# A four-layer residual kernel on 8 cores: layer-0 weights gathered ahead of the vectors, and the orders of all engines laid out anew

## The chip, the cores and the metric

The kernel runs on 8 cores of one Trainium2 chip. Each core computes 4 of the 32 batch rows by the same program, and the cores exchange nothing. The metric is the device time in microseconds of the slowest core, as the median of several executions. A profile of one execution gives a timeline of every engine of every core: PE (TensorE, with its weight loads PEld), DVE (VectorE), ACT (ScalarE), POOL (GpSimd) and the DMA queue of SP (SyncE).

## The reference

For every batch row (128 positions, 512 channels, float32) four layers follow one another, each added to its input:

```python
# layer 0: a linear layer whose weights are chosen by the row's id
x = x + einsum('bnh,boh->bno', x, weight[id7]) + bias[id7][:, None, :]
# layer 1: an adapter chosen by another id, with a layer norm of hidden + adapted
h = relu(einsum('bsh,bha->bsa', x, W1[id8]) + b1[id8])
y = x + einsum('bsa,bah->bsh', h, W2[id8]) + b2[id8]
x = x + layernorm(y) * gamma[id8] + beta[id8]
# layer 2: gates over causal decaying sums
ctx    = causal_ema(x, tau_ctx)
gated  = x * sigmoid([x, ctx] @ Wg.T + bg)
mod    = 0.5 + sigmoid(gelu(x @ Wn1.T + bn1) @ Wn2.T + bn2)          # 32 columns
traces = [causal_ema(gated * mod[d], tau_d) for d in range(32)]
temporal = sum_d softmax(blend)[d] * traces[d]
gate   = sigmoid(temporal @ Wtemp.T + btemp)
soma   = gelu(x @ Wsoma.T + bsoma)
x = x + layernorm((soma * gate) @ Wout.T) * gamma + beta
# layer 3: a Laplacian with reflecting edges and a logistic term
x = x + zX * lap_x(x) + zY * lap_y(x) + zR * x * (1 - x)
```

## The kernel before

The kernel is written with a block for each engine, and semaphores between them. In each block small functions are defined (one step of one batch row or pair of rows each), and below them stands a list of calls written out by hand: the order in which that engine does its steps. An engine runs its list strictly in order, so a step that waits holds up all behind it. Nothing reorders the lists at run time.

Rows are numbered 0 to 3, pairs of rows 0 and 1. The steps that the text speaks of:

- SP loads with plain DMAs, in the order of its list: `ids`, `x(b)` (256 KB each), `wn1` (256 KB), `xT(2)` and `xT(3)` (x of rows 2 and 3, already turned, 256 KB each), and the layer-2 matrices Wg in two halves, Wtemp, Wsoma, Wout (1 MB each, `load_matrix`, L275). The first half of Wg waits until the first half of row 0's layer-0 weights has landed, the second until row 0's adapter weights have.
- ACT's queue loads the vectors' ids, the constants (`load_consts`, 46 KB, L509) and `blend` (64 KB, L512).
- POOL gathers by indirect DMA: the vectors (biases, gammas, betas; `gather_vectors`, L313), the layer-0 weights of row b in two halves of 512 KB (`gather_w0(b, half)`, L322), the adapter weights (`gather_w1(b)`, L330). Rows 2 and 3 reuse the buffers of rows 0 and 1, so their gathers wait until PE has done with these.
- PE: `warm_up(4)` (four transposes of the identity, whose result nobody reads, L1579), `x_turn(b)` (rows 0 and 1 turned), `blend_turn`, `spread_ln(n)`, `l0_bias(b)`, `l1_bias(b)` (a gathered vector spread to 128 partitions by a matmul, L1330), `l0(b, half)` (layer 0, L1365), `x1_turn(b)`, `hidden(b)` (L1380), `adapter(b)` (L1385), `x2_turn(b)`, then layer 2: `mod_hidden`, `gate_ctx`, `gate_x`, `soma_part`, `chunk_weights`, `state`, `spread_states`, `tn_turn`, `gate_part`, `project`, and `lap` and `laplacian`.
- DVE: `table_rows` (the rows that POOL gathers), `exponents` (a chain of 17 small steps from the constants), `blend_shifted`, `vector_lo` (the low part of the vectors, L871), `blend_softmax`, `decays`, then `x1_row(b)`, `y_row(b)` with its statistics, `x2_row(b)`, and the low parts of the weights (`lo_part`, `vj_lo_part`).
- ACT: `logs`, `vector_hi` (the high part of the vectors, L520), `x_turned(b)` (copies of the turned x, L532), `exps`, `copy_ln(n)`, the high parts of the weights (`hi_part`, `vj_hi_part`), and layer 2's tanh and gelu.

Each matmul of layer 2 with a float32 weight is made of high and low parts, hence the many copies. Two waits matter at the start: every matmul with the vectors waits for `vector_lo`, and `l0(b, half)` waits for its turned x and its half of the weights:

```python
def spread_ln(n):
    if n == 0:
        pe.wait_ge(S["pick_made"], 1)
        pe.wait_ge(S["vec_lo"], 1)
...
def l0(b, half):
    ...
    pe.wait_ge(S[f"w0_loaded_{b % 2}_{half}"], 16 * (b // 2 + 1))
```

## Time and profile before

| | |
|---|---|
| median of 3 runs | 154.23 us (153.91 to 154.71) |
| the profiled execution's own time | 155.22 us |
| its span, on core 1, the slowest | 153.4 us |
| spans of the eight cores | 148.9 to 153.4 us |
| PE busy | 141.0 us, 92% of the span |
| DVE, ACT, POOL busy | 110.5, 68.7, 71.6 us |
| moved by DMA | 14.82 MB, nearly all of it in the first 55 us |

The span runs from the first to the last instruction of a core. The time is longer by what lies around it, 1.8 us here. A line of a timeline below gives the start, the duration, the engine, the line of the kernel, the operation, what it writes and reads, the count of instructions merged, and in brackets how long the engine had been idle and what ended that.

### The profile page before, as it was taken

The numbers are of one execution on the slowest core, as the hardware profiler recorded it, in microseconds if no ns is written. First come the engines' busy times: TensorE is split into PE (matmuls) and PEld (weight loads), VectorE is DVE, ScalarE is ACT, GpSimd is POOL, SyncE is SP. The second block draws the span as 40 slices with busy tenths as digits, with TensorE's granted clock in tenths as the row PEclk, the third lists the DMA queues.
The fourth block names the chain that finished last, engine by engine and source line by source line (L and its number), as shares of the span: only waits on it lengthen the run. The fifth ranks groups of instructions, "written<-read, shape, count | busy, mean of one in ns | idle before, by whom it ended". The sixth has DMA issues, their size and how long they took to land. (4 is left out here: it accounts for less than half of the span.)

```text
span 153.4 us, 2375 instructions; the slowest of 8 cores (148.9 to 153.4 us)
## 1 busy us (share of the span) xinstructions
PE 141.0 (92%) x840; PEld 110.4 (72%) x840; DVE 110.5 (72%) x223; ACT 68.7 (45%) x140; POOL 71.6 (47%) x91
## 2 busy tenths in 40 slices
PE   5795899999999999998998999999999979999890
PEld 5594544655479898977996968799998555996540
DVE  1175918379999999999735818592678984888973
ACT  3047935349794894505600343551232234157230
POOL 5476126841220595315899980179583413070020
PEclk9999689999999999999999999999999999999999
DMA  1979999995348840000000000000000000001103
GB/s 38 226 228 311 342 261 345 328 347 167 128 154 226 324 137 2 0 4 0 0 0 0 4 0 2 0 0 4 0 0 0 4 0 0 0 0 64 72 7 137
DMA packets 6286, 14.82 MB, mean 97 GB/s; under 512 B 706, under 2 KB 706, under 8 KB 6274
## 3 DMA queue, kind: packets, MB, share of 16 engines
q1 hardware_dynamic: 4226, 8.13, 17.0%
q0 software_dynamic: 1776, 6.43, 12.8%
q8 instruction: 7, 0.11, 0.3%
q10 hardware_dynamic: 272, 0.11, 0.3%
q14 instruction: 5, 0.04, 0.1%
HBM read 13.62 MB, written 1.05 MB: 96 GB/s over the span
## 5 line engine op out<-in xcount | busy, mean ns | idle before, releaser
L1321 PE MATMUL bank<-x2h,wg_r 128*128 128x256 f32 x192 | 24.2, 283 | 0.2 <-DVE x2h L1004 0.2
L1321 PEld LDWEIGHTS bank<-x2h,wg_r 128*128 128x128 f32 x192 | 23.5, 188 | 0.5 <-DVE x2h L1004 0.3
L425 POOL TENSOR_TENSOR work<-work 128x448 f32<-128x448 f32 (+6 forms) x28 | 20.9, 746 | 5.5 <-DVE work L1055 3.1
L1055 DVE TENSOR_TENSOR work<-bank,work 128x512 f32<-128x512 f32 (+7 forms) x32 | 13.1, 449 | 8.1 <-POOL work L425 4.8
L1365 PE MATMUL bank<-w_land,work 128*128 128x512 f32 x32 | 16.1, 637 | 0.0
L1066 DVE TENSOR_TENSOR w_land<-bank,blend_n 128x512 f32<-128x512 f32 x16 | 10.6, 684 | 4.2 <-PE bank L1505 4.2
L1321 PE MATMUL bank<-x2h,wsoma_r 128*128 128x256 f32 x96 | 12.4, 284 | 0.0
L1321 PE MATMUL bank<-th,wtemp_r 128*128 128x256 f32 x96 | 12.1, 283 | 0.2 <-ACT work L625 0.2
L1314 PEld LDWEIGHTS bank<-ident,work 128*128 128x128 f32 x56 | 7.1, 152 | 7.2 <-issue 3.2
L1541 PE MATMUL bank<-wout_r,x2h 128*128 128x512 f32 x48 | 12.1, 401 | 0.2 <-DVE x2h L1088 0.2
L1321 PEld LDWEIGHTS bank<-th,wtemp_r 128*128 128x128 f32 x96 | 11.8, 188 | 0.3 <-issue 0.2
L1321 PEld LDWEIGHTS bank<-x2h,wsoma_r 128*128 128x128 f32 x96 | 11.7, 188 | 0.0
L1579 PE MATMUL bank<-ident 128*128 128x128 f32 x44 | 10.0, 399 | 1.7 <-POOL ident L336 1.7
L1314 PE MATMUL bank<-ident,work 128*128 128x128 f32 x56 | 9.6, 299 | 1.8 <-DMA work<-in_x 1.1
L322 POOL DMA_INDIRECT w_land<-in_w_rows,rows_t x8 | 7.7, 958 | 7.2 <-PE bank L1365 5.7
L1541 PEld LDWEIGHTS bank<-wout_r,x2h 128*128 128x128 f32 x48 | 8.8, 188 | 3.0 <-DVE x2h L1088 1.0
L1365 PEld LDWEIGHTS bank<-w_land,work 128*128 128x128 f32 x32 | 6.2, 208 | 6.2 <-issue 6.2
L407 POOL TENSOR_TENSOR work<-decay,work 128x512 f32<-128x512 f32 x4 | 5.4, 1348 | 11.2 <-ACT work L597 11.0
L1579 PEld LDWEIGHTS bank<-ident 128*128 128x128 f32 x44 | 8.2, 212 | 2.1 <-POOL ident L336 1.7
L1474 PE MATMUL bank<-ms,vj 128*128 128x256 f32 (+7 forms) x64 | 9.6, 272 | 0.0
L397 POOL TENSOR_TENSOR wtemp_r<-w_land,wtemp_r 128x512 fp32r<-128x512 f32 x4 | 5.7, 1416 | 8.3 <-ACT wtemp_r L538 8.3
L1474 PEld LDWEIGHTS bank<-ms,vj 128*128 128x128 f32 x64 | 8.4, 191 | 0.9 <-issue 0.8
(187 smaller groups left out, 284.1 us busy)
## 6 DMA issues: line engine op xcount, KB each, us to landing
work<-in_L_cond_Wg SPq DMA_DIRECT2D x2, 1024.0 KB
work<-in_x SPq DMA_DIRECT2D x4, 256.0 KB, 6.0
w_land<-in_L_cond_Wtemp SPq DMA_DIRECT2D x1, 1024.0 KB, 5.3
work<-in_L_cond_Wsoma SPq DMA_DIRECT2D x1, 1024.0 KB, 6.7
w_land<-in_L_cond_Wout SPq DMA_DIRECT2D x1, 1024.0 KB
work<-in_xT SPq DMA_DIRECT2D x2, 256.0 KB
out<-w_land SPq DMA_DIRECT2D x2, 256.0 KB, 2.0
out<-work SPq DMA_DIRECT2D x2, 256.0 KB, 2.1
```

The costliest lines, as they stand in the source:

```text
L322: g_.indirect_dma_start(W0_AT[b][:, half * HALF:(half + 1) * HALF], None, (w0_rows_0, w0_rows_1)[half], bass.IndirectOffsetOnAxis(ap=rows_ ...
L397: g_.tensor_tensor(parts[:, 1, a], raw[:, a], parts[:, 0, a].bitcast(f32), ALU.subtract).then_inc(lo_made[n], 1)
L407: g_.tensor_tensor(amat.rearrange("p (k d) -> p k d", d=D), decay[:, :, :], mn[:, b].unsqueeze(1).to_broadcast([P, NK, D]), ALU.mult).then ...
L425: g_.tensor_tensor(dst, dst, src, ALU.add).then_inc(S["acc_ready"], 1)
L1055: ins = v_.tensor_tensor(dst, src, g_q[p][:, 2 * half:2 * half + 2, :, 0:width], ALU.mult)
L1066: v_.tensor_tensor(u[:, s_], RING[k % 2][:, :], blend_n[:, :], ALU.mult).then_inc(S["u_ready"], 1)
L1314: ins = nc.tensor.transpose(dst[:, a * P:(a + 1) * P], src[:, a * P:(a + 1) * P], ident[:, :])
L1321: ins = mm(dst, weight[:, w_part, first_block + a, o * P:(o + 1) * P], act[:, x_part, a], start=(not onto and a + w_part + x_part == 0), s ...
L1365: ins = mm(ROWS[b % 2][:, :], xT[:, b, a], W0_AT[b][:, a * C:(a + 1) * C], start=(a + b == 0), stop=(a == CC - 1), skip_group_check=True)
L1474: ins = mm(RING[n % 2][:, at_:at_ + 2 * width], vj[:, j, a * P:(a + 1) * P], ms[:, :, 0:width], start=True, stop=True)
L1541: ins = mm(OUTS[r][:, :], weight, act, start=first, stop=last, skip_group_check=True)
L1579: nc.tensor.transpose(HALVES[1][:, part % CC * P:(part % CC + 1) * P], ident[:, :], ident[:, :])
```

## The change

No step is added or taken out, and no function is altered: only the lists of calls are written in another order, on all five engines. The core of the diff:

```diff
             load_x(0)
-            load_wn1()
             load_x(1)
             load_x(2)
+            load_matrix(WG_CTX)
             load_xT(2)
-            load_matrix(WG_CTX)
             load_xT(3)
+            load_wn1()
+            load_x(3)
             load_matrix(WG_X)
-            load_x(3)
...
+            gather_w0(0, 0)
             gather_vectors()
-            gather_w0(0, 0)
             gather_w0(0, 1)
+            gather_w0(1, 1)
             gather_w0(1, 0)
-            gather_w0(1, 1)
             gather_w1(0)
             gather_w1(1)
-            mask_spread()
+            gather_w0(2, 1)
             gather_w0(2, 0)
-            gather_w0(2, 1)
+            gather_w0(3, 0)
             x1_plus_beta(0)
-            make_rows_mat()
-            gather_w0(3, 0)
             gather_w0(3, 1)
             x1_plus_beta(1)
+            gather_w1(2)
             rstd1(0)
-            gather_w1(2)
+            make_rows_mat()
+            mask_spread()
             rstd1(1)
...
             load_vector_ids()
+            load_blend()
             load_consts()
+            logs()
             pick_copy()
-            load_blend()
-            logs()
-            vector_hi()
             x_turned(0)
             x_turned(1)
+            vector_hi()
             exps()
             copy_ln(0)
             copy_ln(1)
...
             soma_gelu(1, 1)
+            load_sqrt()
             sg_hi(0, 0)
...
+            ids_broadcast()
             warm_up(4)
             warm_up(4)
             warm_up(4)
-            ids_broadcast()
             warm_up(4)
-            x_turn(0)
+            blend_turn()
             warm_up(4)
             warm_up(4)
             warm_up(4)
+            x_turn(0)
             x_turn(1)
-            blend_turn()
-            warm_up(4)
-            warm_up(4)
-            spread_ln(0)
-            l0_bias(1)
-            spread_ln(1)
             warm_up(4)
             l0(0, 0)
             l0_bias(0)
+            spread_ln(0)
+            spread_ln(1)
+            l0(0, 1)
+            l0_bias(1)
             blend_rows()
-            l0(0, 1)
+            spread_ln(2)
             l0(1, 0)
             x1_turn(0)
             l0(1, 1)
             hidden(0)
             l1_bias(0)
-            spread_ln(2)
             spread_ln(3)
             x1_turn(1)
             adapter(0)
             l1_bias(1)
+            warm_up(4)
             spread_ln(4)
+            l0_bias(2)
+            hidden(1)
+            warm_up(4)
             spread_ln(5)
-            hidden(1)
-            l0_bias(2)
+            warm_up(4)
             adapter(1)
+            x2_turn(0)
             l0(2, 0)
-            x2_turn(0)
+            l0(2, 1)
             spread_ln(6)
             spread_ln(7)
             l0_bias(3)
-            l0(2, 1)
             l0(3, 0)
+            x1_turn(2)
             x2_turn(1)
             l0(3, 1)
-            x1_turn(2)
+            hidden(2)
+            spread_ln(8)
             l1_bias(2)
-            spread_ln(8)
             mod_hidden(0)
             gate_ctx(0, 0)
-            hidden(2)
-            warm_up(4)
             mod(0)
...
-            project(0, 0)
             state(2, 0)
             state(2, 1)
             g_turn(3)
             state(2, 2)
             state(2, 3)
+            project(0, 0)
             project(0, 1)
...
+            project(2, 0)
             lap(1)
-            project(2, 0)
```

The lists of DVE and of the rest of ACT and POOL are reordered in the same manner. On DVE `table_rows`, `exponents`, `blend_shifted`, `vector_lo`, `blend_softmax` and `decays` keep their order at the front; `vj_lo_part(1)` and `(2)` move from ahead of `x1_row(1)` to behind `x2_row(0)` and into `y_row(1)`'s steps, and `low_rows` moves from the front to behind `ctx_sums(0, 1)`.

## Rows read from the trace of the kernel before

**Rows 1.** The cores: span from first to last instruction, mean granted TensorE clock

```profile
core 1: 153.4 us, clock 0.988
core 2: 148.9 us, clock 0.993
...
core 4: 150.9 us, clock 1.000
```

**Rows 2.** Timeline of PE, core 1: start, duration, line, operation, count [idle before]

```profile
15.88 0.93 PE L1330 MATMUL bank<-vec_r,pick_r 64*128 64x512 f32 x3 [2.01 <-issue]
...
17.65 3.12 PE L1365 MATMUL bank<-w_land,work 128*128 128x512 f32 x4
...
27.20 1.05 PE L1380 MATMUL bank<-work,w_land 128*128 128x128 f32 x8
...
34.00 1.88 PE L1365 MATMUL bank<-w_land,work 128*128 128x512 f32 x4
```

**Rows 3.** Timeline of PE, core 2

```profile
15.83 3.60 PE L1365 MATMUL bank<-w_land,work 128*128 128x512 f32 x8
...
22.56 1.13 PE L1380 MATMUL bank<-work,w_land 128*128 128x128 f32 x8 [0.98 <-DMA w_land<-in_w_rows,rows_t]
```

**Rows 4.** Timeline of PE, core 4

```profile
14.75 0.94 PE L1330 MATMUL bank<-vec_r,pick_r 64*128 64x512 f32 x3 [1.67 <-issue]
...
24.43 1.05 PE L1380 MATMUL bank<-work,w_land 128*128 128x128 f32 x8
```

**Rows 5.** Timeline of DVE, core 4

```profile
13.97 0.68 DVE L871 TENSOR_TENSOR vec_r<-vec_raw,vec_r 32x512 fp32r<-32x512 f32 x1
```

**Rows 6.** Timeline of ACT, core 4

```profile
7.86 0.23 ACT L687 ACTIVATE prep<-consts_t 128x34 f32<-128x34 f32 x1 [4.31 <-DMA consts_t<-in_consts]
...
11.64 0.63 ACT L520 ACTIVATE vec_r<-vec_raw 64x512 fp32r<-64x512 f32 x1 [1.75 <-DMA vec_raw<-in_vec_rows,vec_row]
```

**Rows 7.** Stretch, core 1: busy per engine, granted clock, DMA share, GB/s

```profile
15.00:20.00 5.00, 4.12 (x10) 2.40 (x11) 3.85 (x12) 4.93 (x12) 0.72 (x2) 0.67 1.02 348
```

**Rows 8.** Timeline of POOL, core 5: the gathers' issues

```profile
5.70 1.13 POOL L313 DMA_INDIRECT vec_raw<-in_vec_rows,vec_row  x1 [2.40 <-DVE vec_row L867]
7.10 1.08 POOL L322 DMA_INDIRECT w_land<-in_w_rows,rows_t  x1 [0.27 <-issue]
...
10.88 0.94 POOL L322 DMA_INDIRECT w_land<-in_w_rows,rows_t  x1 [0.27 <-issue]
...
18.18 0.94 POOL L322 DMA_INDIRECT w_land<-in_w_rows,rows_t  x1 [1.48 <-PE bank L1365]
```

**Rows 9.** DMA issues, core 5, issued 7.10, 10.88, 12.57, 12.99, 18.18: us to landing

```profile
w_land<-in_w_rows,rows_t POOLq DMA_INDIRECT x1, 5.4
...
w_land<-in_w_rows,rows_t POOLq DMA_INDIRECT x1, 7.0
...
work<-in_L_cond_Wg SPq DMA_DIRECT2D x1, 1024.0 KB, 17.1
work<-in_xT SPq DMA_DIRECT2D x1, 256.0 KB, 18.7
...
w_land<-in_w_rows,rows_t POOLq DMA_INDIRECT x1, 13.0
```

**Rows 10.** The page: costliest groups, mean ns of one transpose's weight load

```profile
L1314 PEld LDWEIGHTS bank<-ident,work 128*128 128x128 f32 x56 | 7.1, 152 | 7.2 <-issue 3.2
```

**Rows 11.** DMA queues, core 5, 9 to 16 us: packets, MB, share

```profile
q0 software_dynamic: 501, 1.84, 85.9%
q1 hardware_dynamic: 1, 0.00, 0.1%
```

**Rows 12.** Timeline of ACT, core 1, late part

```profile
114.69 0.84 ACT L648 ACTIVATE w_land<-bank,consts_t 128x256 f32<-128x256 f32 x2 [2.33 <-PE bank L1321]
...
139.88 1.28 ACT L666 ACT_TABLE_LOAD   x1
```

More of the change, by code:

```diff
@@ L727, in _ @@
             copy_ln(1)
-            mod_weights()
+            x1_turned(0)
             vj_hi_part(0)
             vj_hi_part(1)
-            x1_turned(0)
+            copy_ln(2)
+            relu(0)
             vj_hi_part(2)
-            relu(0)
-            copy_ln(2)
             copy_ln(3)
             x1_turned(1)
+            relu(1)
             vj_hi_part(3)
-            relu(1)
             copy_ln(4)
+            vj_hi_part(4)
+            x2_hi(0)
+            hi_part(WG_CTX, 0)
             copy_ln(5)
-            hi_part(WG_CTX, 0)
@@ L742, in _ @@
-            x2_hi(0)
-            vj_hi_part(4)
+            x2_turned(0)
+            hi_part(WG_CTX, 1)
+            copy_ln(6)
+            mod_weights()
+            hi_part(WG_CTX, 2)
+            x2_hi(1)
+            x1_turned(2)
             vj_hi_part(5)
-            hi_part(WG_CTX, 1)
-            hi_part(WG_CTX, 2)
-            x2_turned(0)
+            x2_turned(1)
             hi_part(WG_CTX, 3)
-            x2_hi(1)
-            copy_ln(6)
-            x2_turned(1)
+            mod_gelu(0)
@@ L752, in _ @@
+            relu(2)
+            hi_part(WG_X, 0)
+            hi_part(WG_X, 1)
+            hi_part(WG_X, 2)
+            hi_part(WG_X, 3)
+            hi_part(TEMP, 0)
+            hi_part(TEMP, 1)
+            hi_part(TEMP, 2)
             vj_hi_part(6)
-            x1_turned(2)
+            mod_tanh(0)
+            x1_turned(3)
+            mod_scaled(0)
+            copy_ln(7)
             vj_hi_part(7)
-            hi_part(WG_X, 0)
-            copy_ln(7)
-            hi_part(WG_X, 1)
-            mod_gelu(0)
@@ L774, in _ @@
             hi_part(SOMA, 3)
-            wg_tanh(0, 0)
-            hi_part(TEMP, 3)
             hi_part(OUT, 1)
-            wg_tanh(0, 1)
+            copy_ln(8)
+            hi_part(OUT, 2)
             relu(3)
             mod_rows(0)
-            hi_part(OUT, 2)
+            wg_tanh(0, 1)
             copy_ln(9)
+            soma_gelu(0, 0)
             x2_hi(2)
@@ L785, in _ @@
             x2_turned(2)
-            soma_gelu(0, 0)
             x2_hi(3)
+            hi_part(TEMP, 3)
             soma_gelu(0, 1)
+            amat_hi(0)
             x2_turned(3)
-            amat_hi(0)
-            amat_hi(1)
             g_hi(1)
             mod_gelu(1)
-            wg_tanh(1, 0)
+            amat_hi(1)
             tn_copy(0)
@@ L797, in _ @@
             mod_scaled(1)
-            mod_on_lo_rows(1)
             hi_part(OUT, 3)
             t_hi(0)
+            wg_tanh(1, 0)
+            mod_on_lo_rows(1)
             wg_tanh(1, 1)
@@ L803, in _ @@
             mod_rows(1)
+            t_hi(1)
             amat_hi(2)
[L805 removed]
             soma_gelu(1, 0)
@@ L815, in _ @@
             tn_copy(2)
+            tn_copy(3)
             t_hi(2)
-            tn_copy(3)
-            edges(0)
-            square(0)
-            t_hi(3)
-            gate_tanh(1, 0)
-            gate_tanh(1, 1)
-            sg_hi(1, 0)
-            gate_tanh(1, 2)
+            t_hi(3)
+            square(0)
+            gate_tanh(1, 0)
+            sg_hi(1, 0)
+            gate_tanh(1, 1)
+            gate_tanh(1, 2)
+            edges(0)
             sg_hi(1, 1)
+            gate_tanh(1, 3)
+            square(1)
+            sg_hi(1, 2)
             edges(1)
-            gate_tanh(1, 3)
-            sg_hi(1, 2)
-            square(1)
             sg_hi(1, 3)
@@ L834, in _ @@
             edges(3)
-            load_sqrt()
             square(3)
@@ L1209, in _ @@
             y_aggregate(3)
+            lo_part(OUT, 1)
             variance(3)
+            gated(0, 1)
+            x2_row(2)
             centred(3)
+            chunk_terms(0, 0)
+            lo_part(OUT, 2)
+            x2_row(3)
             chunk_terms(0, 1)
-            x2_row(3)
             chunk_terms(0, 2)
@@ L1280, in _ @@
             out_centred(1)
+            lap_sum(0)
             soma_gate(1, 0)
             out_variance(1)
+            soma_gate_lo(1, 0)
             x3_row(1)
@@ L1651, in _ @@
             gate_x(0, 1)
+            spread_ln(9)
+            hidden(3)
             chunk_weights(0, 0)
-            spread_ln(9)
             l1_bias(3)
-            hidden(3)
             mod_turn(0)
+            adapter(3)
             soma_part(0, 0)
-            adapter(3)
+            soma_part(0, 1)
+            chunk_weights(0, 1)
             x2_turn(2)
-            chunk_weights(0, 1)
-            soma_part(0, 1)
             chunk_weights(0, 2)
```

131 lines of the change are left out of this document (57 added, 74 removed).

## The prediction, made before the changed kernel was run

> **What bounds the kernel now.** I read the list of cores first, then TensorE's (PE's) timeline of several cores, then VectorE (DVE), ScalarE (ACT) and the DMA issues in the first 35 us. The list says that the eight cores do the same work in 148.9 to 153.4 us [rows 1]: the time is that of the worst core, so what differs between cores matters. PE's timeline shows where they part. From `hidden(0)` to the end each takes the same: 153.4 - 27.20 = 126.2 us in core 1, 148.9 - 22.56 = 126.3 in core 2, 150.9 - 24.43 = 126.5 in core 4 [rows 1 to 4]. So all of the spread is made ahead of `hidden(0)`, and one us gained there by the latest core is one us of the kernel's time, as long as nothing behind it is late for another reason.
>
> What holds the latest cores there is not the layer-0 tables but the vectors. PE does nothing for 2.01 us in core 1 and 1.67 us in core 4 until `spread_ln(0)` starts, at 15.88 and 14.75 [rows 2, 4]. That matmul waits for `vector_lo`, which in core 4 ends at 13.97 + 0.68 = 14.65 [rows 5]. And `vector_lo` is late because DVE runs in order and `exponents` stands ahead of it: the constants land late in this core (ACT waits 4.31 us for them, until 7.86), the chain of small DVE steps and `blend_shifted` fill DVE from there to just ahead of 13.97, while ACT read the gathered vectors at 11.64 already [rows 5, 6]. Only behind that come two spreads, a bias row, a warm-up and then `l0(0, 0)`. In core 1 PE also ran at half clock here: the granted clock is 0.67 of full over 15 to 20 us, a mix of 2.4 and 1.2 GHz, after an idle stretch of 2.01 us, and `l0(0, 0)` took 3.12 us instead of some 1.8 [rows 2, 7] (8 such matmul passes take 3.60 us at full clock, so one half of a layer is 1.8) [rows 3].
>
> **The front, part by part.** Only orders change; all instructions and waits stay.
>
> *`l0(0, 0)` ahead of the vectors.* POOL issues the table's first half at about 5.7, where the vectors stood, instead of 7.10 [rows 8]. It needed 5.4 us to land from there [rows 9]; 1.4 us earlier, and with `wn1` and `xT(2)` (512 KB) no longer ahead of it, it lands at about 10.5 to 11.1. `l0(0, 0)` (1.8 us) has until 14.65 - 1.8 = 12.8 to start, so it runs in the stretch in which PE now idles, even if an `x_turn` holds it up a little; the warm-up in front of it leaves the path as well. Four transposes cost 4 x 152 ns = 0.6 us [rows 10]. Behind `vector_lo` stay the three rows (0.93 us, [rows 4]), `l0(0, 1)`, and only then `blend_rows`. That takes 1.8 + 0.6 = 2.4 us off the path behind `vector_lo`. `spread_ln(2)`, moved up, puts 0.93 / 3 = 0.3 us back.
>
> *`vector_lo` itself.* Its place on DVE does not change, and the constants are now issued behind `blend` on ACT's queue, which may cost them 0 to 0.4 us (one issue). The vectors come as second gather, 1.4 us later (10.88 - 7.10 over three issues gives 1.26 each [rows 8]), so a core that had them early waits up to 1.4 us longer. In a core with late constants the exponents still end last. I take 0 for the slow cores; bounds -1.6 (core 1 also waited for `blend_turn`, which now comes before `x_turn`) and +0.8.
>
> So a core like 4 reaches `hidden(0)` at 24.43 - 2.4 + 0.3 = 22.3. Core 1 comes from 27.20 to 27.20 - 2.1 - 1.3 (half clock) = 23.8, or 22.5 with the better of those bounds.
>
> *The price on the DMA side.* The second half of table 1 is now gathered before the first, but PE wants the first half first, so `l0(1, 0)` waits for the fourth weight gather. Issued at 10.88 it landed 7.0 us later, at 17.9 [rows 8, 9]. `hidden(0)` follows `l0(1, 0)` by two halves and an `x1_turn`, 2 x 1.8 + 0.6 = 4.2 us, so not before 22.1. This bound is about where the slow cores come out, and it takes away what the quick cores could gain (core 2 has 22.56 today [rows 3]). Table 2 is swapped likewise: `l0(2, 0)` waits for the eighth weight gather. The one issued at 18.18 landed 13.0 us later, at 31.2 [rows 8, 9]. PE's own order reaches `l0(2, 0)` at 34.00 - 27.20 = 6.8 us behind `hidden(0)` [rows 2], plus `x2_turn(0)` and the warm-ups now ahead of it, 0.6 + 0.6: with 23 at about 31.2 too. Of the 119.4 us from `l0(2, 0)` to the end (153.4 - 34.00), `x2_turn(0)` and one warm-up of the later part have moved ahead, 1.2 us less.
>
> *Wg, `xT`, `wn1`.* Wg is issued when the first half has landed, some 2 us earlier than today's 12.57, and `xT(2)` goes behind it. Today Wg needs 17.1 us to land and the `xT(3)` behind it 18.7 [rows 9], so `xT(2)` comes at about 10.8 + 18.7 = 29.5, with 1.7 us to spare before `l0(2, 0)` at 31.2. `wn1` comes two transfers later and is wanted behind `l0(3, 1)`, three halves and more later. Both cost nothing, the first by that little; if the cover goes, PE stalls for what is missing.
>
> The Trainium skill (DMA: Bandwidth & Descriptors, Queues, rings and completion order) says that each DMA engine takes turns, packet by packet, between the queue rows that have work. By that Wg would take turns from its issue on with the three table halves that PE wants next. Here it did not at first: between 9 and 16 us POOL's queue moved 1.84 MB and SP's 0.00, though Wg was issued at 12.57 [rows 11]. By the trace Wg costs those halves little, by the page's rule much; that case is the last rival.
>
> **Behind the front.** The rest is a reshuffle of orders in which PE already has work nearly all the time (92% of the span on the page). Walking PE and DVE through both orders with the durations of the timelines, I find small exchanges: three warm-ups between `adapter(0)` and `adapter(1)`, where PE waits for ACT anyway; `project(0, 0)` behind `state(2, 3)`; `project(2, 0)` ahead of `lap(1)`. I take 0; bounds -0.8 and +1.0, one and a half warm-ups either way. `load_sqrt` moves from the end to behind `soma_gelu(1, 1)`; today the load for Sqrt stands at 139.88, takes 1.28 us and is hidden, as ACT waits there for DVE [rows 12]. In its new place it costs up to two loads, 2.6 us, of which ACT idles 2.33 us ahead of `gate_tanh(0, 1)` [rows 12]; 0.3 us late there meets slack on DVE. The Trainium skill (ScalarE: Activation LUTs, What ACT_TABLE_LOAD costs) puts a switch of table sets at about 2.66 us with its drain, twice the trace's 1.28; by that estimate `gate_tanh(0, 1)` would be 3 us late and the sum about 1 us higher.
>
> **The sum.** Latest core's `hidden(0)`: 22.3 (like core 4) to 23.8 (half clock again), I take 23.2. 23.2 + 126.3 = 149.5 us of span; by the other route 31.2 + 119.4 - 1.2 = 149.4. The profiled execution took 155.22 us with a span of 153.4, so 1.8 lie around it: 151.3. Eight cores draw their DMA luck separately, and the latest counts; half the distance of the two estimates for core 1, 0.7 us, on top gives **152.0 us**. The profiled execution was 1.0 us above the median of the runs, 154.23, so against that I forecast -2.2 us.
>
> **The rivals.**
> *The transfers take the place of the wait* (18%). Every table order is now swapped and `xT` lies behind a megabyte. For it: Wg's 17.1 us and the 13.0 us of a late gather [rows 9]. Against it: PE is not there earlier than about 31. If `xT(2)` or the eighth gather lands at 33.5, the end is 33.5 + 118.2 + 1.8 = 153.5; at 34.2, 154.2: no change.
> *More than expected* (12%): the front's idle stretch is filled, so no core falls to half clock, and `blend` comes early. Then all cores are at 22.1 and the time is 22.1 + 126.3 + 1.8 = 150.2.
> *Slower* (12%): Wg shares the engines with the table halves from its issue. Place: `l0(1, 0)`, waiting for the fourth weight gather. If that takes as long as the gather that ran beside Wg, 13.0 instead of 7.0 us [rows 9], it lands at 23.9, `hidden(0)` is at 28.1 and the time 28.1 + 126.3 + 1.8 = 156.2. It decides from a landing of 22.7 on (155.0).
>
> **How the numbers follow.** The forecast has 58%. A difference of 0.5% (0.8 us) is about what a measurement of this kernel can tell from none. Faster by more than that, below 153.46: the forecast, the better case, 70%; within: 18%, the transfers; slower: 12%. Range 150.2 to 154.3: from the better case to the no-change case; the slower rival is left out, and some of the better one. The forecast's own range is 150.6 to 153.4.
>
> **What would show it.** In the changed kernel's profile `l0(0, 0)` must end before `vector_lo` does, and `l0(0, 1)` follow the three rows directly. The latest core's `hidden(0)` must lie at 22 to 24 and all cores within 2 us of each other; PE's waits at `l0(1, 0)` and `l0(2, 0)` must name a DMA. I am wrong if `vector_lo` ends later than 16 in any core, if `hidden(0)` to the end is longer than 127.5 us with no DMA named, or if Wg's bytes run beside the first four weight gathers.

## The result and the profile after

The changed kernel is slower: 161.74 us median (159.37 to 161.87) against 154.61 us (153.91 to 155.15) for the kernel before in the same comparison, a ratio of 1.040 with a 95% interval of 1.034 to 1.046. The forecast was 152.0 us. Ratios and ranges of times below leave out the executions in which some of the cores ran slower at a lower granted clock; the profiled one of the changed kernel, 160.9 us, is such a one (as are those of e1, o, r, s and t), so its half clock is read as an effect of the change only where the profiles of e2, e3 and f, which are not, show it too.

The list of cores, whose counterpart is [rows 1]:

```profile
core 2: 153.6 us, clock 1.000
core 3: 159.2 us, clock 0.978
core 4: 152.3 us, clock 1.000
...
core 6: 158.4 us, clock 0.956
```

The cores lie 6.9 us apart now, 4.5 before [rows 1]. Core 4 stood at full clock all the way; its PE timeline (start, duration, engine, line, operation; in brackets the idle time and what ended it) answers to [rows 4]:

```profile
10.81 1.96 PE L1365 MATMUL bank<-w_land,work 128*128 128x512 f32 x4 [1.47 <-DMA w_land<-in_w_rows,rows_t]
13.42 0.93 PE L1330 MATMUL bank<-vec_r,pick_r 64*128 64x512 f32 x3 [0.65 <-DVE vec_r L871]
...
17.63 1.98 PE L1365 MATMUL bank<-w_land,work 128*128 128x512 f32 x4
...
21.60 1.05 PE L1380 MATMUL bank<-work,w_land 128*128 128x128 f32 x8
...
30.09 3.60 PE L1365 MATMUL bank<-w_land,work 128*128 128x512 f32 x8
...
46.62 6.00 PE L1321 MATMUL bank<-x2h,wg_r 128*128 128x256 f32 x48
55.03 3.14 PE L1321 MATMUL bank<-x2h,wg_r 128*128 128x256 f32 x24 [2.42 <-DVE bank L1010]
```

In this core the front came out about as forecast (22.3): `l0(0,0)` at 10.81 when its first gather lands, three spread rows at 13.42, `hidden(0)` at 21.60 where the kernel before had 24.43 [rows 4]. But from there to the end it takes 152.3 - 21.60 = 130.7 us, not 126.5. The largest new piece is the last row: PE stands 2.42 us ahead of `gate_x(0,1)` for VectorE's `ctx_sums(0,1)` (L1010). All eight cores have this wait, 2.39 to 2.60 us. `l0(1,0)` at 17.63 and `l0(2,0)` at 30.09 wait for no transfer.

Core 3, the latest:

```profile
15.35 3.41 PE L1365 MATMUL bank<-w_land,work 128*128 128x512 f32 x4 [2.22 <-ACT work L532]
18.68 1.18 PE L1330 MATMUL bank<-vec_r,pick_r 64*128 64x512 f32 x3
...
27.12 1.05 PE L1380 MATMUL bank<-work,w_land 128*128 128x128 f32 x8
```

There the front gained nothing: `hidden(0)` at 27.12, where core 1 had 27.20 before [rows 2]. `l0(0,0)` waited for its turned x until 15.35 and then took 3.41 us. Over 12 to 23 us, and again in `gate_x(0,1)` behind the wait, this core's granted clock is below full, a mix of 2.4 and 1.2 GHz (the columns are the stretch, its length, the busy time of PE, PEld, DVE, ACT and POOL with instructions, the granted clock, the DMA share and GB/s):

```profile
12.00:23.00 11.00, 8.78 (x26) 3.99 (x24) 6.15 (x19) 6.66 (x13) 1.60 (x2) 0.84 0.97 285
...
60.53:64.99 4.46, 4.46 (x25) 4.33 (x25) 4.24 (x11) 3.07 (x6) 0.96 (x1) 0.66 0.01 2
```

`gate_x(0,1)` took 3.14 us in core 4 and 4.46 here. The whole miss in the latest core: its span of 159.2 is 27.1 to `hidden(0)` and 132.1 behind it, against a forecast of 23.9 (23.2 and the 0.7 for the latest of eight) and 126.3. So 3.2 us are lost ahead of `hidden(0)` and 5.8 behind it.

Why `ctx_sums(0,1)` is late stands in the timelines of core 4. First DVE in the kernel before, where `vj_lo_part(5)` and `vj_lo_part(6)` take 1.42 us together, then DVE and POOL in the changed kernel:

```profile
47.15 1.42 DVE L957 SCALAR_TENSOR_TENSOR vj<-blend_n,prep,vj 64x512 fp32r<-64x512 f32 x2
...
49.21 1.22 DVE L1010 TENSOR_TENSOR_SCAN bank<-ctx_decay,bank 128x512 f32<-128x512 f32 x1
...
52.43 1.22 DVE L1010 TENSOR_TENSOR_SCAN bank<-ctx_decay,bank 128x512 f32<-128x512 f32 x1
```

```profile
47.96 1.22 DVE L1010 TENSOR_TENSOR_SCAN bank<-ctx_decay,bank 128x512 f32<-128x512 f32 x1
49.21 3.71 DVE L957 SCALAR_TENSOR_TENSOR vj<-blend_n,prep,vj 64x512 fp32r<-64x512 f32 x1
...
53.78 1.20 DVE L1010 TENSOR_TENSOR_SCAN bank<-ctx_decay,bank 128x512 f32<-128x512 f32 x1
```

```profile
48.77 1.01 POOL L330 DMA_INDIRECT w_land<-in_w_rows,rows_t  x1 [0.17 <-issue]
49.81 1.31 POOL L397 TENSOR_TENSOR wtemp_r<-w_land,wtemp_r 128x512 fp32r<-128x512 f32 x1
51.07 1.29 POOL L375 TENSOR_TENSOR work<-work 128x512 f32<-128x512 f32 x1
```

`vj_lo_part(6)` (L957), which the change put between the two scans, lasts 3.71 us where the others of its kind in this core take 0.75. It counts as busy, so no list of waits shows it. Its ACT copy was made at 47.34; it ends 0.56 us behind GpSimd's `lo_part(TEMP,1)` and `x1_plus_beta(3)` (51.07 + 1.29 = 52.36). In all eight cores it lasts 3.69 to 3.71 us.

### The profile page after: what moved, and what is told of

The parts are those of the page before. It is cut to its first block and busy times, and to the rows that moved or that the text cites. A ratio compares the mean times of both kernels' runs of the same rounds, so it can differ in the third digit from the quotient of the medians.

```text
span 159.2 us, 2377 instructions; the slowest of 8 cores (152.3 to 159.2 us)
## 1 busy us (share of the span) xinstructions
PE 143.0 (90%) x840; PEld 111.4 (70%) x840; DVE 111.1 (70%) x223; ACT 70.6 (44%) x142; POOL 73.7 (46%) x91
## 5 line engine op out<-in xcount | busy, mean ns | idle before, releaser
L1321 PE MATMUL bank<-x2h,wg_r 128*128 128x256 f32 x192 | 25.8, 293 | 2.4 <-DVE bank L1010 2.4
L1321 PEld LDWEIGHTS bank<-x2h,wg_r 128*128 128x128 f32 x192 | 24.9, 199 | 2.9 <-DVE bank L1010 2.6
L425 POOL TENSOR_TENSOR work<-work 128x448 f32<-128x448 f32 (+6 forms) x28 | 21.4, 765 | 6.8 <-DVE work L1055 4.6
L1365 PE MATMUL bank<-w_land,work 128*128 128x512 f32 x32 | 16.7, 654 | 2.2 <-ACT work L532 2.2
L1066 DVE TENSOR_TENSOR w_land<-bank,blend_n 128x512 f32<-128x512 f32 x16 | 10.8, 686 | 4.4 <-PE bank L1505 4.2
L1321 PE MATMUL bank<-th,wtemp_r 128*128 128x256 f32 x96 | 12.1, 283 | 0.2 <-issue 0.2
L397 POOL TENSOR_TENSOR wtemp_r<-w_land,wtemp_r 128x512 fp32r<-128x512 f32 x4 | 6.9, 1715 | 8.5 <-ACT wtemp_r L538 8.5
L957 DVE SCALAR_TENSOR_TENSOR vj<-blend_n,prep,vj 64x512 fp32r<-64x512 f32 x8 | 9.8, 1230 | 0.3
L1314 PE MATMUL bank<-ident,work 128*128 128x128 f32 x56 | 8.9, 291 | 0.7 <-ACT work L565 0.7
L1579 PE MATMUL bank<-ident 128*128 128x128 f32 x44 | 9.0, 372 | 0.0
```

Source lines behind the costliest of these rows:

```text
L397: g_.tensor_tensor(parts[:, 1, a], raw[:, a], parts[:, 0, a].bitcast(f32), ALU.subtract).then_inc(lo_made[n], 1)
L425: g_.tensor_tensor(dst, dst, src, ALU.add).then_inc(S["acc_ready"], 1)
L957: v_.scalar_tensor_tensor(vj[lows, j], blend_n[lows, :], alpha_j[lows, j:j + 1], vj[lows, j].bitcast(f32), ALU.mult, ALU.subtract).then_in ...
L1066: v_.tensor_tensor(u[:, s_], RING[k % 2][:, :], blend_n[:, :], ALU.mult).then_inc(S["u_ready"], 1)
L1314: ins = nc.tensor.transpose(dst[:, a * P:(a + 1) * P], src[:, a * P:(a + 1) * P], ident[:, :])
L1321: ins = mm(dst, weight[:, w_part, first_block + a, o * P:(o + 1) * P], act[:, x_part, a], start=(not onto and a + w_part + x_part == 0), s ...
```

## The experiments

Five questions, each with its runs: is the wait ahead of `gate_x(0,1)` the loss; is the front a gain by itself; do the transfers cost; what spoils the changed front; and what is the part worth keeping. Ratios are to the kernel before in the same comparison.

### Behind the front

**e1_scan_early** (on the changed kernel, VectorE):

```
 ctx_sums(0, 0)
+ctx_sums(0, 1)
 vj_lo_part(6)
 y_stats(2)
 y_aggregate(2)
-ctx_sums(0, 1)
```

> The changed kernel with one call of VectorE moved: ctx_sums(0,1) directly behind ctx_sums(0,0), ahead of vj_lo_part(6), y_stats(2) and y_aggregate(2). Theory A (TensorE's idle 2.4 to 2.6 us ahead of gate_x(0,1), and the half clock that four cores show right behind it, come from VectorE reaching ctx_sums(0,1) late): the idle time is gone in all eight cores, gate_x(0,1) runs at 3.1 us everywhere, hidden(0) to the end falls from 130.7-132.2 to 128.0-128.7, and the time from 161.7 to 157.5-159. Theory B (what is lost is lost ahead of hidden(0), in the front of the latest core): the idle time goes, but something else is late next, the time stays within 0.8 us of 161.7. Theory C (the transfers in their new order): no change of the time either, and a wait that names a transfer appears behind hidden(0).

Measured: ratio 1.035 (1.023 to 1.046), 158.6 to 160.4 us. The wait at `gate_x(0,1)` is gone in all cores. But 1.07 to 1.28 us of idle time appear ahead of `chunk_weights(0,0)`, the next step that needs VectorE, in every core. PE and DVE of core 4, the one that shows full clock all the way behind the front (in the other seven the granted clock falls at some time between 70 and 90 us):

```profile
60.04 0.47 PE L1474 MATMUL bank<-ms,vj 128*128 128x256 f32 x2 [1.07 <-issue]
```

```profile
59.52 0.42 DVE L1017 TENSOR_TENSOR ms<-work,msh 128x256 fp32r<-128x256 f32 x1
```

The releaser is not named, but `mod_split(0)` (L1017) ends at 59.94. `hidden(0)` to the end is 129.3 in this core, 130.7 before the move: of the 2.4 us, 1.1 were given back at once.

**e2_no_late_warm**:

```
-warm_up(4)      three times, between adapter(0) and adapter(1)
```

> The changed kernel without the three warm_up(4) that it puts between adapter(0) and adapter(1). They stand as 12 products of some 0.11 us each. If they lie on TensorE's path (theory A's second term), hidden(0) to mod_hidden(0) falls from 18.95 by 1.0-1.3 us and the time by about 1 us (160.5-161). If TensorE waits there anyway, as the prediction said, nothing changes (161.7 within 0.5) and an idle time of about 1 us appears between adapter(0) and l0(2,0). If they keep the clock up, products after them show half clock and the time grows by over 1 us.

Measured: 160.65 to 161.7 us, no gain that can be told. Yet `hidden(0)` to `mod_hidden(0)` falls from 18.95 to 18.02-18.12 us in seven cores, and no idle time takes its place there (in core 1 it is 18.57, with 0.31 us of it): the 12 products do lie on PE's path, 0.9 us, as theory A said and the prediction denied. The whole way gains less than that: from `hidden(0)` to the end the cores at full clock (0, 1, 5) take 130.3 us, against 130.7 to 131.0 in the changed kernel, as the products ahead of the wait for the scan now take 6.32 us instead of 6.00 (they wait for `ctx_sums(0,0)`). And half clock behind that wait is there again in four of eight cores (2, 4, 6, 7: `gate_x(0,1)` takes 4.45 to 4.62), after 2.58 to 2.60 us of idle time, which cores 0, 3 and 5 have too and yet take 3.14. A gain of some 0.5 us lies inside the scatter of the changed kernel's runs.

**e3_pool_later** (GpSimd):

```
-lo_part(TEMP, 0)
 gather_w1(3)
-lo_part(TEMP, 1)
 x1_plus_beta(3)
 rstd1(2)
 state_weights(0)
 rstd1(3)
+lo_part(TEMP, 0)
+lo_part(TEMP, 1)
 lo_part(TEMP, 2)
```

> The changed kernel with two calls of GpSimd moved: lo_part(TEMP,0) and lo_part(TEMP,1) behind rstd1(3). VectorE's list is untouched. Theory A1 (vj_lo_part(6) lasts 3.7 us in place of 0.75 because GpSimd's lo_part(TEMP,1) and x1_plus_beta(3) run beside it): vj_lo_part(6) falls to about 0.75 us, ctx_sums(0,1) is ready before gate_x(0,0) ends, TensorE's idle 2.4-2.6 us is gone, the time falls to 157.5-159 as in the run with the scan moved. Theory A2 (vj_lo_part(6) waits for its ACT copy, or VectorE is simply full): it keeps 3.7 us or the idle time stays above 1.5 us, and the time stays within 0.8 us of 161.7.

Measured: 160.6 to 161.9 us. Core 3, GpSimd, then VectorE, then PE:

```profile
54.22 1.28 POOL L375 TENSOR_TENSOR work<-work 128x512 f32<-128x512 f32 x1 [10.33 <-ACT work L528]
...
68.02 4.83 POOL L397 TENSOR_TENSOR wtemp_r<-w_land,wtemp_r 128x512 fp32r<-128x512 f32 x3
```

```profile
54.36 1.70 DVE L957 SCALAR_TENSOR_TENSOR vj<-blend_n,prep,vj 64x512 fp32r<-64x512 f32 x1
...
68.21 1.79 DVE L994 SCALAR_TENSOR_TENSOR work<-work 128x512 f32<-128x512 f32 x1
...
71.63 1.76 DVE L999 SCALAR_TENSOR_TENSOR work<-work 128x512 f32<-128x512 f32 x1
```

```profile
58.17 3.14 PE L1321 MATMUL bank<-x2h,wg_r 128*128 128x256 f32 x24 [0.40 <-DVE bank L1010]
...
74.05 1.92 PE L1474 MATMUL bank<-ms,vj 128*128 128x224 f32 x8 [2.04 <-DVE work L1055]
```

This shows the hold: with one GpSimd instruction beside it instead of two `vj_lo_part(6)` takes 1.70 us and again ends 0.56 us behind it (54.22 + 1.28 = 55.50), and the wait falls to 0.40. The two moved instructions, now in a row of three at 68 to 73, hold VectorE's L994 and L999 there (0.75 each with nothing of GpSimd's beside them), and PE waits 2.04 us for `chunk_terms` with half clock behind it. Theory A1 had the mechanism right and the gain wrong. The Trainium skill (SBUF — State Buffer, SBUF: two separate sides) says that a VectorE instruction with two SBUF inputs and a GpSimd instruction that reads SBUF exclude each other for a whole instruction. The trace agrees, and here VectorE waited through two GpSimd instructions in a row.

**h_three_repairs** (scan early, no late warm-ups, and):

```
+low_rows()              first on VectorE again
 lo_part(SOMA, 0)
+mod_split(0)            from behind lo_part(SOMA, 2)
```

> The changed kernel with three places put back: ctx_sums(0,1) directly behind ctx_sums(0,0), low_rows first again and mod_split(0) right behind lo_part(SOMA,0) on VectorE (the next idle time that the run with the moved scan showed, 1.07-1.28 us ahead of chunk_weights(0,0), is put down to mod_split(0) behind low_rows), and TensorE without the three warm-ups. Theory A (the loss behind the front is a sum of named idle times and products: 2.4 + 0.9 + the half clock that follows idle time): hidden(0) to the end 127.3-128.3 in the cores at full clock (130.7 in the changed kernel, less 2.4 and 0.9), and with the latest hidden(0) at 25-27.1 the time is 154.5-157.5. Theory D (VectorE and GpSimd are simply full there, so whatever is put ahead makes the next step late): an idle time of over 1 us appears at a new place between 55 and 80 us, half clock with it, and the time stays above 158.

Measured: ratio 1.030 (1.016 to 1.044), 158.7 to 160.2 us. Between the theories: in core 1, the one at full clock throughout, `hidden(0)` to the end is 128.84 us (128.6 and 128.75 in cores 4 and 7, at full clock behind the front), 1.9 less than in the changed kernel. New idle times of 0.43 (ahead of `x2_turn(0)`) and 0.74 to 0.78 us (two ahead of `chunk_weights`, in some cores one) name VectorE, and the granted clock falls between 70 and 80 us in four cores (0, 2, 3, 5). So some 2.5 us of the 4.5 stay, and which small waits they lie in is not shown.

### The front alone

**f_front_only**: the kernel before, with the changed lists of GpSimd up to `gather_w1(1)`, of ScalarE up to `copy_ln(1)` and of PE up to `hidden(0)`.

> The kernel before with the change's front alone: GpSimd's list up to gather_w1(1), ScalarE's up to copy_ln(1), TensorE's up to hidden(0) are the changed kernel's, all that follows, VectorE and SyncE are the kernel before. Theory A (the front is no worse, the loss is behind it): hidden(0) to the end is 126.2-126.5 as before, hidden(0) of the latest core at 24-27, the time 152.3-155.3, so no slower than before's 154.6. Theory B (the front itself costs): hidden(0) of the latest core at 28 or later and the time at 156.5 or more. Theory C (Wg's early start is what hurts): the time is that of theory A here, since SyncE's order is the kernel before.

Measured: 154.4 and 155.4 us; no ratio could be told from so few. `hidden(0)` to the end is 125.9 to 126.2 us in all eight cores, `hidden(0)` at 21.66 to 27.10, latest in core 3 again, with the granted clock below full at some time between 12 and 21 us in seven cores. So the 4.5 us are made by the lists behind the front or by the transfers (further down), and the changed front by itself gains nothing where it counts.

**m_before_l0_first**: the kernel before, with only the part on which the prediction rested.

```
 POOL   gather_w0(0, 0) ahead of gather_vectors()
 ACT    x_turned(0), x_turned(1) ahead of vector_hi()
 PE     warm_up(4)
-       spread_ln(0)  l0_bias(1)  spread_ln(1)
        l0(0, 0)  l0_bias(0)
-       blend_rows()
+       spread_ln(0)  spread_ln(1)
        l0(0, 1)
+       l0_bias(1)  blend_rows()
```

> The kernel before with only the part of the change that the prediction lived on: the first weight gather ahead of the vectors' gather, l0(0,0) ahead of the three spread rows on TensorE, and on ScalarE the turned x copied ahead of vector_hi. All else, the transfers, the blend's turn behind the x turns and every step behind hidden(0), is the kernel before. Theory A: hidden(0) of the latest core falls from 27.2 to 24-25.5, hidden(0) to the end stays 126.2-126.5, the time is 151.8-153.5, faster than before. Theory B (the latest core's l0(0,0) is held by its turned x and not by its vectors): l0(0,0) stays at 14-16 us in the latest core, hidden(0) there at 26-27.5, the time within 0.8 us of before's 154.2.

Measured: ratio 0.990 (0.981 to 0.998), 151.5 to 153.2 us. The same kernel again, for a narrower interval, is **m_again**:

> The kernel before with l0(0,0) first once more (the same kernel as in its first run), for a narrower interval. Theory A: 151.5-153.2 us again where before stands at 154.0-155.9, a ratio of 0.98-0.99; hidden(0) at 22-24 in every core and 126.2-126.5 us from there to the end. If the first run was luck, the ratio's interval holds 1.

Measured: ratio 0.982 (0.976 to 0.988), 151.2 to 152.1 us against 153.3 to 155.3. This beats both kernels. `hidden(0)` stands at 21.96 to 23.55 us in the first profile and 21.79 to 23.87 in the second, in all eight cores, and 126.2 to 126.5 us follow. Core 3 in the second, the core that was latest in the changed kernel:

```profile
13.87 1.96 PE L1365 MATMUL bank<-w_land,work 128*128 128x512 f32 x4 [1.12 <-DMA w_land<-in_w_rows,rows_t]
15.76 0.95 PE L1330 MATMUL bank<-vec_r,pick_r 64*128 64x512 f32 x3
...
23.52 1.05 PE L1380 MATMUL bank<-work,w_land 128*128 128x128 f32 x8
```

`l0(0,0)` ends, the spread rows follow at once, and from 12 to 23 us the granted clock is 1.00:

```profile
12.00:23.00 11.00, 9.88 (x34) 4.66 (x33) 7.38 (x18) 8.68 (x17) 6.23 (x7) 1.00 0.99 316
```

**m2_before_l0_first_warm**: six more `warm_up(4)` ahead of `l0(0,0)`.

> The same kernel as the one before with l0(0,0) first, with six more warm_up(4) (24 products, 2.6 us at full clock) right ahead of l0(0,0). If the half clock of the front (3 to 7 us of it in six of eight cores of the run of the front alone) comes from TensorE's idle time ahead of l0(0,0), it is gone in most cores and hidden(0) of the latest core is 1 to 1.7 us earlier than without them; if the warm-ups only delay l0(0,0), its start is 1 to 2.6 us later in the early cores and the time 0.5 to 1.5 us longer.

Measured: ratio 1.001 (0.996 to 1.006). `l0(0,0)` starts at 14.0 to 17.6 instead of 12.1 to 13.6, and there was little half clock to save: the second reading, and dearer than it said.

### What spoils the changed front

**o_m_blend_first**: m_before_l0_first, with the change's list ahead of `l0(0,0)` on PE.

```
+ids_broadcast()  warm_up(4) x4  blend_turn()  warm_up(4) x3
 x_turn(0)  x_turn(1)  warm_up(4)
```

> The kernel with l0(0,0) first, with only TensorE's list ahead of l0(0,0) taken from the change: ids_broadcast and 16 warm-up products, then blend_turn, then 12 warm-ups, and only then the two x turns. ScalarE, GpSimd and SyncE stay. Theory E (the change's front loses its gain because the x turns stand behind blend_turn's wait for the condition and 12 warm-ups): l0(0,0) of the latest core moves from 13.6 to 14.5-16, hidden(0) there from 23.6 to 25-27, with half clock between 12 and 20 us in several cores, and the time by 1.5-3.5 us to 153.5-156. Theory F (it is ScalarE's order, the condition's load ahead of the constants): hidden(0) stays at 22-24 and the time within 0.8 us of the kernel without it.

Measured: ratio 1.000 (0.995 to 1.005), so 1.8% slower than m_again and back where before stood. In cores 2 to 5 of its profile (the granted clock of the others is 0.82 to 0.84) `l0(0,0)` stands at 15.2 to 16.1 and `hidden(0)` at 24.8 to 25.7. Theory E by its place; of the half clock it also forecast there is some in one of these four only. The amount is not the change's own, since here the condition is still loaded behind the constants.

**r_after_warm_behind** (on the changed kernel):

```
 blend_turn()
-warm_up(4) x3
 x_turn(0)
 x_turn(1)
+warm_up(4) x3
 warm_up(4)
```

> The changed kernel with its 12 warm-up products moved from ahead of the two x turns to directly behind them, ahead of l0(0,0); nothing else. Theory E (the changed front loses its gain where TensorE stands idle between the x turns and l0(0,0) or the vectors, and runs at half clock behind that): the half clock between 12 and 20 us that four of eight cores show goes in most of them, hidden(0) of the latest core moves from 27.1 to 24-26 us, the time from 161.7 to 159-160.5, with the loss behind hidden(0) as it was (130.7-132.2). Theory F (constants that land late hold VectorE's vector_lo and with it the spread rows, whatever TensorE does): hidden(0) stays at 26-27.5 in the latest core and the time within 0.8 us of 161.7.

Measured: ratio 1.027 (1.021 to 1.033), 157.6 to 159.5 us; the profiled execution took 163.1. `hidden(0)` comes at 21.6 to 23.8 in seven cores, core 3 among them at 22.56; core 1 is at 27.1. Theory E for the most part. Core 1 speaks for theory F: `l0(0,0)` is early, but the rows wait 1.98 us for the vectors, and what follows is at half clock:

```profile
10.20 1.96 PE L1365 MATMUL bank<-w_land,work 128*128 128x512 f32 x4
14.13 1.47 PE L1330 MATMUL bank<-vec_r,pick_r 64*128 64x512 f32 x3 [1.98 <-issue]
15.53 3.78 PE L1365 MATMUL bank<-w_land,work 128*128 128x512 f32 x4
```

In no core of this run do ScalarE's copies of x come late, but PE still waits 1.0 to 2.3 us for `vector_lo` in all eight: that part of theory F is not touched by the move.

In the changed kernel the constants are issued third on ScalarE's queue, behind the condition. In its core 3 they hold ScalarE until 8.51; then `vector_hi` (L520) stands behind the turned x, and VectorE's `vector_lo` (L871) behind that. ScalarE, then VectorE of that core, and last ScalarE of core 4 of m_again, where the constants are issued ahead of the condition (over the eight cores this row stands at 4.7 to 8.1 us in the three profiles with the constants ahead, before, m and m_again, and at 6.3 to 9.0 in the three with the condition ahead, the changed kernel, f and r):

```profile
8.51 0.23 ACT L687 ACTIVATE prep<-consts_t 128x34 f32<-128x34 f32 x1 [4.77 <-DMA consts_t<-in_consts]
...
14.70 1.08 ACT L532 ACTIVATE work<-bank 128x512 f32<-128x512 f32 x2 [4.03 <-remote]
15.67 0.62 ACT L520 ACTIVATE vec_r<-vec_raw 64x512 fp32r<-64x512 f32 x1
```

```profile
16.32 0.68 DVE L871 TENSOR_TENSOR vec_r<-vec_raw,vec_r 32x512 fp32r<-32x512 f32 x1 [1.88 <-ACT vec_r L520]
```

```profile
4.96 0.23 ACT L687 ACTIVATE prep<-consts_t 128x34 f32<-128x34 f32 x1 [1.41 <-DMA consts_t<-in_consts]
```

**p_after_with_m_front**: the changed kernel with m's PE list ahead of `l0(0,0)` and m's ScalarE list up to `copy_ln(1)`.

> The changed kernel with another front: on TensorE the x turns ahead of blend_turn as in the kernel before, on ScalarE the kernel before's loads (constants ahead of the condition). All behind l0(0,0) on TensorE and behind copy_ln(1) on ScalarE, and VectorE, GpSimd and SyncE, is the changed kernel. If front and rear add up: hidden(0) at 22-24 in every core and 130.5-133 us from there to the end (the idle time ahead of gate_x(0,1), the warm-ups and the half clock stay), so 154.5-158 against 161.7. If they don't (the rear gets worse when the front comes earlier): hidden(0) to the end grows over 133 and the time stays above 159.

Measured: 164.2 us, a single execution. Front and rear do not add up: `l0(0,0)` is early (11.0 to 13.4), but `hidden(0)` comes at 25.2 to 29.9, because `l0(1,0)` now waits for a gather, 2.9 us in core 4 and 3.9 in core 0. Core 4:

```profile
21.35 2.42 PE L1365 MATMUL bank<-w_land,work 128*128 128x512 f32 x4 [2.88 <-DMA w_land<-in_w_rows,rows_t]
```

This is the "slower" rival of the prediction, in a kernel where `ids_broadcast` is late again. The next runs tell why.

### The transfers

**g_front_and_transfers**: f_front_only with the change's whole list on SyncE and the swapped halves of the third table.

> The kernel with the changed front (as in the run of the front alone) and in addition the changed order of the transfers: SyncE's whole list (Wg issued second, x turned and Wn behind it) and the swapped halves of the third layer-0 token's weights. Behind hidden(0) the engines' lists are the kernel before. Theory C (the transfers in their new order cost time): hidden(0) to the end grows from 126.05 to over 127, with an idle time that names a transfer, and the time to 156.5 or more against 154.4-155.4 of the front alone. Theory A (the loss is in the lists behind the front, not in the transfers): hidden(0) to the end 126.0-126.6, the time 154-155.5.

Measured: 165.8 us, ratio 1.095 (1.077 to 1.112). That tells nothing of theory C, for a reason in ScalarE's timeline of core 0:

```profile
30.18 0.63 ACT L707 ACTIVATE wn_r<-prep 128x512 fp32r<-128x512 f32 x1 [12.86 <-DMA prep<-in_wn]
```

`mod_weights()` of the kernel before stands ahead of `x1_turned(0)` and waited 12.9 us for Wn, which the new order loads behind Wg and both turned x. The edit leaves `mod_weights()` in its old place, while the change moves it back for this.

**q_front_transfers_wn**: the same with `mod_weights()` behind `copy_ln(6)` on ScalarE and behind `lo_part(WG_CTX, 2)` on VectorE.

> The kernel with the changed front and the changed order of the transfers on the kernel before's rear, now with mod_weights at the change's place on ScalarE and late on VectorE, so that no engine stands at Wn. Theory A (the transfers in their new order cost nothing, the earlier run was spoiled by mod_weights alone): hidden(0) at 21.6-27.2 as with the front alone, 126.0-126.8 from there to the end, the time 154-156.5. Theory C: l0(1,0) or a later step waits over 0.5 us for a gather, hidden(0) of the latest core at 28 or later or hidden(0) to the end over 127.5, the time over 157.

Measured: ratio 1.008 (1.003 to 1.012), 154.0 to 156.3 us. `hidden(0)` at 22.8 to 26.6, 126.0 to 127.2 us behind it; three cores wait 0.4 to 0.9 us for a gather there. Theory A: with the gathers as early as the change has them, the new order of the transfers costs little (the front alone had 154.4 and 155.4), and the lists behind the front stay as the cause.

**n_m_and_transfers**: m with SyncE's new list, `mod_weights` late and both pairs of halves swapped.

> The same kernel with the change's order of the transfers on top: SyncE's whole list, the swapped halves of the second and third token's weights, and, since Wn now lands behind Wg, mod_weights at the change's place on ScalarE (behind copy_ln(6)) and behind lo_part(WG_CTX,2) on VectorE. This repeats the question that the run of the front and the transfers left open, where ScalarE stood 3 to 10 us at mod_weights for Wn ahead of x1_turned(0). Theory A (the order of the transfers costs nothing by itself): hidden(0) at 22-24, 126.2-126.8 us from there to the end, the time within 0.8 us of the kernel without it (151.5-153.2). Theory C: an idle time that names a transfer, hidden(0) to the end over 127.2, the time over 153.8.

Measured: ratio 1.018 (1.010 to 1.026). Theory C's wait is there; core 5 of PE, and the four weight gathers as GpSimd issues them in this kernel:

```profile
21.92 3.75 PE L1365 MATMUL bank<-w_land,work 128*128 128x512 f32 x4 [5.20 <-DMA w_land<-in_w_rows,rows_t]
```

```profile
5.61 1.18 POOL L322 DMA_INDIRECT w_land<-in_w_rows,rows_t  x1 [2.32 <-DVE rows_t L863]
...
10.97 0.94 POOL L322 DMA_INDIRECT w_land<-in_w_rows,rows_t  x1 [0.27 <-issue]
```

In the changed kernel the same core issues these at 3.92 and 8.97, ahead of Wg (10.10), and the fourth landed at 16.7. Here the fourth is issued behind Wg (9.99) and lands at 21.8. How the queues shared the engines over 9 to 16 us in core 5, in the changed kernel and then in n (packets, MB, share; q0 carries the gathers, q1 SyncE's loads; the counterpart is [rows 11]):

```profile
q0 software_dynamic: 494, 1.76, 84.2%
q1 hardware_dynamic: 107, 0.22, 8.0%
```

```profile
q0 software_dynamic: 266, 0.89, 45.0%
q1 hardware_dynamic: 286, 0.59, 43.4%
```

Most of this difference is the time at which Wg's bytes begin to move. In the changed kernel Wg is issued at 10.10, yet SyncE's queue moves nothing until 14 us, then has 28% against 79% over 14 to 16 us and 49% against 43% over 16 to 18. In n, issued at 9.99, it has 85% against 11% over 12 to 14 us already. Why the start differs is not shown. The Trainium skill (DMA: Bandwidth & Descriptors, Queues, rings and completion order) says that a DMA engine takes turns, packet by packet, between the queue rows that have work; the trace of the changed kernel agrees from 16 us on, 49% against 43%.

**s_m_transfers_unswapped**: as n, with the halves in the order of before.

> The kernel with l0(0,0) first and the changed order on SyncE, mod_weights late, but the weights' halves in the kernel before's order (the first half of the second token's table third, not fourth). With both, l0(1,0) waited 2.9-5.2 us for the fourth gather. If it is the swapped halves that make l0(1,0) wait, l0(1,0) waits under 1 us here, hidden(0) stands at 22-24.5 and the time at 151.3-153. If it is Wg's bytes beside the gathers, l0(1,0) still waits 2 us or more, hidden(0) of the latest core is at 26-28.5 and the time at 154.5-157.

Measured: ratio 0.999 (0.995 to 1.004). Between the two readings: the swap costs some 3 us (157.0 against 154.2), the rest of the new order as much again (against m_again's 151.3): seven of eight cores wait 1.5 to 4.1 us for gathers ahead of `hidden(0)`. So the price of which the prediction warned exists, and it depends on when the gathers start. That the changed kernel escapes it because its gathers are issued ahead of Wg, with `ids_broadcast` first on PE, is argued from q (ids first, waits of 0.4 to 0.9 us) against n and p (ids later, up to 5.2); no run has n with `ids_broadcast` first, so it is not shown by itself.

**t_m_ids_first**: m with `ids_broadcast()` ahead of PE's first warm-ups.

> The kernel with l0(0,0) first, and ids_broadcast ahead of TensorE's first 12 warm-ups, as the change has it: the gathers start at 3.9 us in place of 5.6. In the kernel without it l0(0,0) waits 0.6-1.2 us for its first weight gather in most cores, and hidden(0) 1.2-1.5 us for a gather in two. If those waits bind, hidden(0) comes 0.6-1.5 us earlier in the latest core (22-23) and the time is 150-151.2, faster than both kernels. If vectors and constants bind next, hidden(0) stays at 23.5 and the time within 0.5 us of 151.6. If idle TensorE ahead of the vectors brings half clock, the time is 152-153.

Measured: ratio 0.986 (0.981 to 0.992), not to be told from m_again's 0.982. `hidden(0)` comes earlier in six cores (21.4 to 23.2) and later in two (25.1 and 25.4, one waiting 2.2 us for `vector_lo`, the other 2.2 for its gather).

## Why the prediction was wrong

- **"Behind the front. ... I take 0; bounds -0.8 and +1.0".** This step failed most. The four cores at full clock behind the front (2, 4, 5, 7) lost some 4.5 us: they take 130.7 to 131.0 from `hidden(0)` to the end, where seven cores took 126.2 to 126.5 before (core 5 took 127.4, as it waits 0.9 for a gather at `l0(2,0)`). The others lost up to 8. Named parts: 2.4 us of idle time ahead of `gate_x(0,1)`, of which putting the scan back returns 1.4 (e1); 0.9 for the three warm-ups, of which the prediction said that PE waits for ACT there anyway, and of which e2 got back 0.4 to 0.7; 0.5 of idle time ahead of `chunk_weights` at 69.4. The rest, some 0.7, was not taken apart. The walk through both orders used the durations of the timelines of before, where seven of the eight instructions of `vj_lo_part` in core 4 take 0.75. What was missed is that a duration is no constant: beside GpSimd's two instructions the same one takes 3.7. The trace of before had a sign of it, as one of the eight lasted 1.83 us there, ending 0.56 us behind a GpSimd instruction.
- **The clock behind that idle time.** No term stood for it. In the kernel before the granted clock is 1.00 from 24 us to the end in every core. In the changed one `gate_x(0,1)` takes 4.29 to 4.53 us instead of 3.14 in four cores (0, 1, 3, 6), 1.2 to 1.4 us each.
- **"Latest core's `hidden(0)`: 22.3 (like core 4) to 23.8".** It was 27.12. Cores 4 and 2 (21.60, 22.78) came out about as worked out, the other six lie at 24 or above, and all cores 5.5 us apart, not 2. In the two latest cores, 3 and 1, the step that failed is "`l0(0, 0)` (1.8 us) has until 14.65 - 1.8 = 12.8 to start, so it runs in the stretch in which PE now idles, even if an `x_turn` holds it up a little". It started at 15.35 and 13.44, behind idle times of 2.22 and 3.52 us, took 3.41 and 3.25 us at less than full clock, and ended at 18.76 and 16.69, behind `vector_lo` (17.00 and 16.15). PE had its turned x late: in core 3 `blend_turn`, which waits 1.31 us for its transfer, and 12 warm-ups put the x turns at 10.98 to 12.69, and ScalarE's copy comes 2.0 us behind them, at 14.70; in core 1 it comes 3.3 us behind them, at 12.79. These steps ahead of the x turns were not priced, except as a possible gain.
- **"I take 0 for the slow cores", of `vector_lo`.** In the other six cores PE does wait for it, 0.65 to 2.2 us, so there it is this term that was mis-sized. It ends at 13.27 to 17.00 in the changed kernel and at 11.43 to 15.78 before, and compared core by core it comes 0.4 to 4.4 us later in all but core 4. The constants come 1 to 1.6 us later behind the condition, not "0 to 0.4", and ScalarE's copies of x stand ahead of `vector_hi`. Two of the signs that the prediction named for being wrong came: `vector_lo` ended later than 16, and `hidden(0)` to the end was longer than 127.5 with no DMA named.
- **The front's mechanism**, `l0(0,0)` ahead of the vectors, is worth about what was forecast when it stands alone, with the transfers of before: m_again has `hidden(0)` at 23.87 at the latest, 126.2 us behind it, and 151.3 us.
- **The transfers.** The landing of the first gather (10.5 to 11.1 forecast, about 10.7 in core 4) came out right by luck. In core 5 the gather is issued at 3.93, not at 5.7, as `ids_broadcast` is now first on PE, which the prediction did not use, and it needs 6.7 us to land, not 5.4; the two misses cancel. The waits for a DMA at `l0(1,0)` and `l0(2,0)` did not come: core 5's fourth gather landed at 16.7, and core 4 reached `l0(2,0)` at 30.09, ahead of the 31.2 worked out for its gather, with nothing to wait for. Wg took little from the first gathers (0.22 MB against 1.76 over 9 to 16 us). `load_sqrt` cost nothing: from `gate_part(0,0)` to the end it takes 49.9 us, 50.0 before. The rival "slower" had the right sign with another place and another price.

Still open: in cores 0 to 3 the semaphore that x turns raise came up to 4.8 us behind the rows of their products ("remote" in core 3's row above), and the trace doesn't say what held it. How much of the 2.5 us that three repairs leave is VectorE's load and how much GpSimd's hold is open too.

## What to carry to other kernels

When an order is laid out anew, price each move against what runs beside it in its new place: a VectorE step ahead of a scan that PE needs was cheap until GpSimd's run fell on it. Take the one move whose mechanism the trace shows, alone: it gained 1.8% here, and the package around it lost 4%. And treat a step that is said to hide behind a wait as unhidden until a row shows that wait in the new order.

## What the hardware showed unasked

- A VectorE instruction with two SBUF inputs (0.75 us) lasted 3.7 us beside two GpSimd instructions and 1.7 beside one, each time ending 0.54 to 0.56 us behind GpSimd; the profile counts all of it as busy.
- The same idle time of PE, 2.4 to 2.6 us, was followed by half clock in some cores and not in others of one execution (e2: 2, 4, 6 and 7, not 0, 3 and 5).
- A gather issued 1.1 us ahead of Wg landed 7.7 us after its issue, one issued 1.0 us behind Wg 10.8 us after (core 5, changed kernel and n).
